# Token weights loaded and split in thirds, the bias rows' load moved behind them, fewer dummy products at the start

## The diff under test

The token weights come in three loads with three semaphores instead of two, and each third is split on its own. A(0) multiplies the high parts of all three thirds as they come, then the low part of the first, low x with the first two thirds, the low part of the second, and then tile by tile what is left of the last third. The bias rows are loaded by the SP queue behind the second sequence, ahead of wi, and no longer by the ACT queue. Fourteen dummies instead of nineteen. The counts that other engines wait for grow by one; these edits are cut.

```diff
@@ -48,6 +48,7 @@
 PART = ((0, 6), (6, 8))
 LAST_PART = ((0, 2), (2, 4), (4, 6), (6, 8))
 TAPS = 4
+NTOK = 3
 NJ = len(SHIFTS) * KX
 NQ, NR = 41, 3
 X_AT = (0, NR * (NQ + 1), 2 * NR * (NQ + 1))
...
@@ -59,7 +60,7 @@
 
 S_CONVW, S_CONVB, S_BG, S_BASE, S_B1 = 0, 12, 15, 21, 24
 S_COLS = 32
-WARM_UP, KEEP_WARM = 19, 12
+WARM_UP, KEEP_WARM = 14, 12
 SP_STEPS, SP_TERMS, SP_SPLIT = 20, 9, 2
 
 
...
@@ -195,7 +196,7 @@
 
 
         in_x = [sem("in_x0"), sem("in_x1")]
-        in_tok = [sem("in_tok0"), sem("in_tok1")]
+        in_tok = [sem(f"in_tok{k}") for k in range(NTOK)]
         in_wi, in_wg, in_wo = sem("in_wi"), sem("in_wg"), sem("in_wo")
         in_w1, in_w2, in_par, in_row = sem("in_w1"), sem("in_w2"), sem("in_par"), sem("in_row")
         out_stored = [sem("out_stored0"), sem("out_stored1")]
...
@@ -333,19 +334,20 @@
                     sp_eng.dma_start(out[n][:, t], outb[0:TT, p, t]).then_inc(out_stored[p], 16)
 
             load(0, 0)
-            for k in (0, 1):
-                cols = slice(k * NJ // 2 * DIM, (k + 1) * NJ // 2 * DIM)
+            for k in range(NTOK):
+                cols = slice(k * NJ // NTOK * DIM, (k + 1) * NJ // NTOK * DIM)
                 sp_eng.dma_start(stage_a[:, cols], wtokT[:, cols]).then_inc(in_tok[k], 16)
             load(1, 1)
+            sp_eng.dma_start(row[:, :, :], rows.partition_broadcast(P)).then_inc(in_row, 16)
             sp_eng.dma_start(stage_i, wiT).then_inc(in_wi, 16)
             sp_eng.dma_start(stage_c, wgT).then_inc(in_wg, 16)
 
-            sp_eng.wait_ge(w_hi, 2)
-            sp_eng.wait_ge(w_lo, 2)
+            sp_eng.wait_ge(w_hi, NTOK)
+            sp_eng.wait_ge(w_lo, NTOK)
             sp_eng.dma_start(stage_a, w1T).then_inc(in_w1, 16)
             sp_eng.dma_start(stage_o, woT).then_inc(in_wo, 16)
 
-            sp_eng.wait_ge(w_hi, 4)
+            sp_eng.wait_ge(w_hi, NTOK + 2)
             sp_eng.wait_ge(wg_lo, KH)
             sp_eng.dma_start(stage_b, w2T).then_inc(in_w2, 16)
             load(2, 0)
...
@@ -512,7 +514,6 @@
         @block.scalar
         def _(act):
             act.dma_start(par[:, :], params).then_inc(in_par, 16)
-            act.dma_start(row[:, :, :], rows.partition_broadcast(P)).then_inc(in_row, 16)
 
 
             act.wait_ge(sp_step, 2)
...
@@ -564,8 +565,8 @@
                                    scale=scale).then_inc(gw_hi, 1)
 
             x_part(0, 0)
-            for k in (0, 1):
-                js = slice(k * NJ // 2, (k + 1) * NJ // 2)
+            for k in range(NTOK):
+                js = slice(k * NJ // NTOK, (k + 1) * NJ // NTOK)
                 hi_part(tok_wh[:, js], tok_raw[:, js], in_tok[k])
             x_part(1, 1)
             hi_part(wi_h[:, :, :].rearrange("p a b -> p (a b)"), stage_i, in_wi)
...
@@ -1238,23 +1239,26 @@
                     return split_product(ps[0:TT, BANK_TOK[t], 0:DIM], [pairs[w] for w in which],
                                          j == 0 and 0 in which, j == NJ - 1 and 2 in which)
 
+                def add_all(k, which):
+                    for t in range(NT):
+                        for j in range(k * NJ // NTOK, (k + 1) * NJ // NTOK):
+                            add(t, j, which)
+
                 pe.wait_ge(x_hi, 1)
-                pe.wait_ge(w_hi, 1)
+                for k in range(NTOK):
+                    pe.wait_ge(w_hi, k + 1)
+                    add_all(k, (0,))
+                pe.wait_ge(w_lo, 1)
+                add_all(0, (1,))
+                pe.wait_ge(x_split, 1)
+                add_all(0, (2,))
+                add_all(1, (2,))
+                pe.wait_ge(w_lo, 2)
+                add_all(1, (1,))
+                pe.wait_ge(w_lo, 3)
                 for t in range(NT):
-                    for j in range(NJ // 2):
-                        add(t, j, (0,))
-                pe.wait_ge(w_lo, 1)
-                for t in range(NT):
-                    for j in range(NJ // 2):
-                        add(t, j, (1,))
-                pe.wait_ge(x_split, 1)
-                for t in range(NT):
-                    for j in range(NJ // 2):
-                        add(t, j, (2,))
-                pe.wait_ge(w_lo, 2)
-                for t in range(NT):
-                    for j in range(NJ // 2, NJ):
-                        ins = add(t, j, (0, 1, 2))
+                    for j in range(2 * NJ // NTOK, NJ):
+                        ins = add(t, j, (1, 2))
                     ins.then_inc(tok_done, 1)
 
             def A_terms(n):
```

More of the change, by code:

```diff
@@ L487, in wg_low @@
             def wg_low(k):
-                pool.wait_ge(w_hi, 4)
+                pool.wait_ge(w_hi, NTOK + 2)
                 pool.tensor_tensor(wg_l[:, k], stage_c[:, k * 2 * HID:(k + 1) * 2 * HID], raw(wg_h[:, k]),
@@ L494, in _ @@
             split_x(1, 1)
-            pool.wait_ge(w_hi, 3)
+            pool.wait_ge(w_hi, NTOK + 1)
             pool.tensor_tensor(wi_l[:, :, :].rearrange("p a b -> p (a b)"), stage_i,
@@ L640, in decays @@
                     if at(n, 0):
-                        act.wait_ge(w_lo, 3)
+                        act.wait_ge(w_lo, NTOK + 1)
                     if at(n, 2):
@@ L1044, in wg_low @@
             def wg_low(k):
-                dve.wait_ge(w_hi, 4)
+                dve.wait_ge(w_hi, NTOK + 2)
                 dve.tensor_tensor(wg_l[:, k], stage_c[:, k * 2 * HID:(k + 1) * 2 * HID], raw(wg_h[:, k]),
@@ L1062, in _ @@
             xa_low(1, BANK_T1_SECOND)
-            lo_part(5, flat(wo_l), stage_o, flat(wo_h))
+            lo_part(NTOK + 3, flat(wo_l), stage_o, flat(wo_h))
             def first(i, p):
@@ L1540, in body @@
                               stop=True).then_inc(alpha_sum, 1)
-                    pe.wait_ge(w_lo, 3)
+                    pe.wait_ge(w_lo, NTOK + 1)
                     A(2, (0,))
```

## The computation

```python
h = concat(x[:, 0:369], x[:, 3:372], x[:, 6:375]) @ W.T + b        # token projection, 768 -> 256
h = h + rglru(layernorm(h))     # Wi, causal conv of 4 taps, gates by Wg, linear scan, gelu gate, Wo
h = h + ffn(layernorm(h))       # binarized w1, gelu, binarized w2
```

## Baseline

| | |
|---|---|
| time, median of 3 | 608.65 us |
| profiled execution | 608.72 us, span 606.9 us |
| TensorE matmul busy | 581.8 us (96%) |
| VectorE, ScalarE, GpSimd busy | 524.4, 443.2, 203.8 us |
| granted TensorE clock, mean | 0.984 |
| first slice of 40 (15 us): TensorE, DMA busy share in tenths; bytes moved | 8, 8; 320 GB/s |

### Profiler output for the unedited kernel

The page is one execution under the profiler, slowest core; times in us unless marked ns, Lnnn a source line. Parts: engine busy times, 40 slices in busy tenths (PEclk is TensorE's granted clock), DMA queues, the critical chain, the costliest instruction groups (busy, mean ns, idle before and its releaser), DMA issues.

```text
span 606.9 us, 10462 instructions
## 1 busy us (share of the span) xinstructions
PE 581.8 (96%) x3976; PEld 575.5 (95%) x3976; DVE 524.4 (86%) x1132; ACT 443.2 (73%) x659; POOL 203.8 (34%) x200
## 2 busy tenths in 40 slices
PE   8999699799999999999999999999999999999895
PEld 8989689799999999999999999999999999999785
DVE  4876889898898989899898989999898989978764
ACT  4687665785959687795959688695959778694842
POOL 4414442507043351606143251605234250401140
PEclk9999979899999999999999999999999999999989
DMA  8400000100101010000101010010101000000001
GB/s 320 147 1 27 0 1 1 31 20 2 52 1 50 1 41 12 21 30 3 50 2 52 1 37 14 4 49 1 51 2 50 3 14 14 5 22 1 27 1 50
DMA packets 5918, 18.38 MB, mean 30 GB/s; under 512 B 582, under 2 KB 951, under 8 KB 5484
## 3 DMA queue, kind: packets, MB, share of 16 engines
q1 hardware_dynamic: 5580, 17.43, 8.6%
q10 hardware_dynamic: 288, 0.28, 0.2%
HBM read 11.67 MB, written 6.05 MB: 29 GB/s over the span
## 4 chain that ended last, share of the span: by engine, by line
PE 69%; DVE 11%; issue 10%; ACT 6%; POOL 2%; DMA 1%; SPq 0%; ACTq 0%; DVEq 0%; POOLq 0%
PE ps L1225 66%; PE ps L1297 3%; DVE uc L953 2%; DVE xn L932 1%; DMA sums<-wtokT 1%; DVE state L998 1%; POOL rstd L419 1%; ACT g_h L668 1%; DVE state L1006 1%; ACT decay L633 1%; DVE state L991 1%; POOL v_l L405 1%; DVE g_l L1023 1%; ACT state L617 0%; DVE state L978 0%
## 5 line engine op out<-in xcount | busy, mean ns | idle before, releaser
L405 POOL TENSOR_TENSOR v_l<-v,v_h 128x1230 fp32r<-128x1230 f32 x13 | 44.4, 3416 | 213.1 <-ACT v_h L548 213.1
L1225 PE MATMUL ps<-u_h,wg_h 128*128 128x370 f32 x288 | 97.9, 340 | 1.1 <-DVE u_l L973 1.1
L1225 PE MATMUL ps<-u_l,wg_h 128*128 128x370 f32 x288 | 96.0, 333 | 0.0
L1225 PE MATMUL ps<-u_h,wg_l 128*128 128x370 f32 x288 | 95.8, 333 | 0.0
L1225 PE MATMUL ps<-xb_h,w_sign 128*128 128x370 f32 x256 | 87.8, 343 | 2.3 <-DVE xb_l L984 2.2
L1225 PE MATMUL ps<-w_sign,g_l 128*123 128x256 f32 x384 | 89.3, 281 | 0.0
L1225 PE MATMUL ps<-w_sign,g_h 128*123 128x256 f32 x384 | 89.1, 281 | 0.0
L1225 PE MATMUL ps<-xb_l,w_sign 128*128 128x370 f32 x256 | 86.3, 337 | 0.0
L953 DVE SCALAR_TENSOR_TENSOR uc<-ps,par,uc 128x368 f32<-128x368 f32 (+2 forms) x144 | 77.0, 593 | 2.0 <-ACT uc L590 1.6
L659 ACT ACTIVATE g<-ps,par,alpha 128x369 f32<-128x369 f32 x128 | 75.2, 695 | 2.3 <-PE ps L1225 2.2
L1225 PEld LDWEIGHTS ps<-w_sign,g_l 128*123 128x123 f32 x384 | 69.2, 184 | 0.0
(11 more groups left out here) (174 smaller groups left out, 1639.5 us busy)
## 6 DMA issues: line engine op xcount, KB each, us to landing
x_raw<-xT SPq DMA_DIRECT2D x16, 375.0 KB, 8.9
out<-sums SPq DMA_DIRECT2D x15, 369.0 KB
g<-wgT SPq DMA_DIRECT2D x1, 1152.0 KB, 10.7
sums<-w1T SPq DMA_DIRECT2D x1, 1024.0 KB, 6.2
g<-w2T SPq DMA_DIRECT2D x1, 1024.0 KB, 4.8
sums<-wtokT SPq DMA_DIRECT2D x2, 384.0 KB, 6.4
uc<-wiT SPq DMA_DIRECT2D x1, 768.0 KB, 8.5
beta<-woT SPq DMA_DIRECT2D x1, 384.0 KB, 7.6
```

What stands on the lines that cost most here:

```text
L405: pool.tensor_tensor(v_l[:, :, :, :].rearrange("p j k t -> p (j k t)"), v[:, :, :, :].rearrange("p j k t -> p (j k t)"), raw(v_h[:, :, :, ...
L1225: ins = pe.matmul(acc, a, b, start=(first and k == 0), stop=(last and k == len(pairs) - 1))
```

## Expected

The prediction took the opening's chain, from token weights over A(0) to the first normalization, as the bound; GpSimd's low part of wi limits the gain to 0.7 us: 608.65 - 0.7 = 607.9 us, range 607.2 to 608.6.

## Timing with the edit

Change in run time: +0.3%.

The changed kernel takes 610.62 us (median of 12 executions, 609.81 to 612.55) against 608.93 us before in the same runs (608.25 to 610.37); the ratio is 1.003, with a 95% interval of 1.0019 to 1.0041. It is slower by 1.7 us. The profiled execution took 610.08 us, 1.36 us more than that of before.

What follows compares the result with a forecast made beforehand.

Steps and rivals of the forecast that it cites:

- GpSimd's idle time of 0.72 us ahead of the reciprocal root: Before the first normalization: GpSimd idles 0.72 us before the root, all that can be gained unless wi lands earlier.
- Products were to start at 6.1: Opening of A(0): after fourteen dummies ending at 5.6, products start from 6.1 us, 2.3 us sooner.
- The half microsecond for the tail of the load: Landing of the first third of the token weights: half a microsecond allowed in estimating products from 6.1 us.
- The first tile: A(0): complete after 46 products instead of 36, costing 1.2 us, so VectorE adds it 1.1 us sooner than at 13.00.
- A wait of 1 us of TensorE ahead of the transposes: After A(0) and A(1): with xn at about 17.9, TensorE waits about 1 us before the transposes.
- the strongest way to slower: Load queue: rows' load holds wi back 2 us, its low part ends at 18.3, root 1.3 us late, time 609.9 us.

## Afterwards

### Why the prediction was wrong

The forecast was 607.9 us, a gain of 0.7, with a chance of 0.07 for slower by over 0.2%; the kernel takes 610.62, 1.7 us or 0.3% more than before.

**The main cause.** The rows' load no longer goes ahead of the second sequence, so that sequence is split for GpSimd from 7.70 us instead of 9.31, and GpSimd subtracts its low part from 8.61, in the middle of VectorE's subtractions for the low parts of the token weights. The two don't run together: VectorE's three take 3.21 us instead of the 1.90 that they take alone, and the second one has all the excess (2.00 us from 8.80, the other two 0.69 and 0.68). The load of w1 waits for them (issued at 11.49 instead of 10.28), its signs occupy ScalarE until 21.13 instead of 18.42, and in one profile, of the changed kernel with six dummies added ahead of the transposes, the products of the first token projection, A(0), waited 2.1 us for the low parts as well. One added wait, which lets GpSimd start that part after VectorE's, brings the changed kernel from 610.62 to 608.80 us, a ratio of 1.0003 to the kernel before (0.9993 to 1.0013). Putting the rows' load back on its old queue, which makes the second sequence, and the weights with it, late again, brings it to 608.27. The collision costs most together with the new order: with only the rows' load moved, halves and the old order kept, VectorE's low parts took 3.15 us and the kernel lost 0.5 us (609.42). This is the first step that failed: the prediction looked at the rows' load only as something that stands ahead of the weights and wi; what else would move up, and whom it would meet, wasn't asked, and the collision stood in the sum at nothing.

**The second step that failed: what could be gained.** The prediction read GpSimd's idle time of 0.72 us ahead of the reciprocal root as room that earlier tiles could use. It isn't room. VectorE's first moment didn't run beside GpSimd's low part of wi in any profile, so where the statistics are done before that part, the moments end some 0.64 us after it, and the root follows: from the end of wi's low part to the start of the normalization it is 2.26 us before (16.32 to 18.58), 2.26 after (16.96 to 19.22), and 2.26 or 2.27 with the rows moved alone, with them put back and with the second sequence held back. With wi's low part taken off this stretch, the moment took 0.17 us instead of 1.88, and the normalization started at 17.39 instead of 19.22. So the landing of wi set the start all along, and A(0), which this change hurries, had nothing to give. That is why the change wins nothing even without the collision: with it taken away the normalization started at 18.63, against 18.58 before.

The moment adds two operands from SBUF, as the subtractions of the low parts do; the adds of a tile, with one operand in PSUM, took 0.41 us beside the same GpSimd operation. The Trainium skill, "SBUF — State Buffer", section "Who interferes with whom", says that a VectorE instruction with two SBUF inputs contends with a GpSimd instruction that reads SBUF, and calls the ports that the two engines share an exclusive lock. The trace agrees, with 1.88 us against 0.17 for the same moment, which ended 0.03 us after GpSimd's operation.

**The sequence of the sum.** Products were to start at 6.1 and started at 6.64: fourteen dummies took 5.75 us, not 4.46. The first ones are slower than the mean of nineteen (29 of the 38 records of the kernel before fill 5.04 us), and in the changed kernel the slow pace lasted longer (7 records from 5 to 6 us against 11); why, isn't shown. The half microsecond for the tail of the load, which no row gave, played no part: the first third was split from 4.93 to about 5.5, ahead of the end of the dummies. The first tile was added at 12.62, 0.38 us sooner and not 1.1. The early thirds didn't bring the low parts forward either (8.19 against 8.35), because VectorE's seven small operations on the parameters ended only at 8.15; GpSimd's low part of the first sequence holds the first of them, before the change as after it (1.73 us before, where an unheld one takes 0.17). None of this matters behind the hold on the moment.

**The idle TensorE.** A wait of 1 us of TensorE ahead of the transposes was forecast, without a price. It was 2.06 us, and the granted clock stood at half from 20 to 23 us: the third tile of the second token projection took 3.07 us for eighteen products, against 18 x 0.121 = 2.2 at the pace before. In the changed kernel's trace this path sets the first convolution step, at 26.06 instead of 24.78. With the full clock, by estimate, ScalarE would still have held it to about 25.8: its pass over the magnitudes of w1 ends at 25.22 instead of 24.20, and the first tap takes 0.56 behind it. In four profiles (before, rows' load moved alone, rows' load put back, second sequence held back) the first convolution step starts 6.19 or 6.20 us after the normalization, in the changed kernel 6.84. So of the 1.28 us of this one execution 0.64 came with the late normalization; of the other 0.64, by estimate, some 0.4 belong to the late signs and the rest to the clock.

**What the strongest way to slower had right.** It named wi held back by 2 us by the rows' load, with 609.9 us. That this lies near the measured 610.62 is luck. wi did land later in the profiled execution, by 0.65 us (split from 11.85 instead of 11.20). A late wi does cost something where it occurs: in the profile with the rows' load moved alone it was split from 11.76, and the first convolution step moved from 24.78 to 25.34, at the full clock. But over the six profiles with the rows' load ahead of it wi's split starts anywhere from 11.10 to 11.85, 11.44 in the mean, and the kernel with that load moved and the collision taken away is as fast as before.

**What stays open.** Each kernel left one profile, and an execution's time also depends on where the granted clock falls later, so how the 1.7 us divide between the late signs of w1, the fallen clock, a late wi and executions in which A(0) waits isn't settled; that the loss goes with the collision is what the medians show. Dummies meant to keep the clock up in the changed kernel fell into an execution of the last kind (611.37 us in the median of four) and showed nothing about it. The load of w1 is issued 1.21 us later and lands 2.7 us later, while the core's transfers run at 227 to 303 GB/s from 13 to 16 us instead of 362 to 435; why wasn't tried, nor why wi's landing scatters by 0.75 us. No run takes away both the collision and the hold on the moment, so what an earlier normalization would be worth isn't shown.

### What to carry to other kernels

When a load moves in a queue, list what lands earlier because of it, and which engines will then work at the same time; a subtraction from SBUF on GpSimd and one on VectorE took turns here. Idle time ahead of an operation isn't slack until the operations that released it have their usual length: a tiny operation that lasts until another engine's long one ends is a hidden wait, and no view of waits listed it here. Where the order of two such operations matters, one wait settles it.

### What the runs showed of the hardware that was not expected

- A VectorE operation held by GpSimd shows as a longer operation, not as idle time: 1.88 us instead of 0.17 for a moment of 123x6. Of the seven small operations on the parameters, which took 4.17 us in the kernel with six dummies, two were held (1.75 and 1.40 us, one beside each of GpSimd's two subtractions).
- The hold seems to go both ways. The reciprocal root on GpSimd took 1.50 us in the changed kernel, where VectorE's low part of wg had just started (17.52, the root at 17.68), and 1.51 in the six others with that order; it took 0.86 us in the one where the root came first (15.94, the low part at 16.52).
- Waits of 2.06 us of TensorE (the changed kernel), 2.09 (with six dummies) and 1.93 (with wi's low part later) were each followed by about 3 us at half the granted clock; one of 1.83 us (with the second sequence held back) and one of 1.78 (with the rows' load put back) were not.
- The place of the bias rows' load set when the weights came, though they were in another queue: with the rows on the ACT queue the first part of the weights was split from 7.15 and 7.40 us, with the rows behind the second sequence on the SP queue from 4.58 to 5.35.
